# Eleven finished tiles transposed by a transfer of 16-bit halves instead of by TensorE

**Trace summary.** One profiled execution on the slowest core, in us unless ns is written; L12 is line 12 of the kernel. 1 busy time (PEld: TensorE's weight loads), 2 busy tenths in 40 slices (PEclk: granted clock), 3 DMA queues, 4 the chain that ended last, 5 costly groups with the idle time before them and its releaser, 6 DMA issues.

```text
span 388.5 us, 6864 instructions
## 1 busy us (share of the span) xinstructions
PE 364.1 (94%) x2179; PEld 189.6 (49%) x2179; DVE 317.1 (82%) x631; ACT 287.0 (74%) x489; POOL 247.4 (64%) x268
## 2 busy tenths in 40 slices
PE   3998999999999999999999999999999999999940
PEld 1544555555555555555555555555555555555520
DVE  7888788889888778888788888778878888787786
ACT  3666777777788777888887777788888677767743
POOL 1886555555575566656755656878866656588773
PEclk9999999999999999999999999999999999999995
DMA  8757655444555545555423322353332233235304
GB/s 240 174 72 164 128 118 117 100 109 110 120 128 132 111 108 119 122 116 133 84 54 71 68 56 55 67 121 84 84 84 54 54 70 69 54 56 126 92 27 136
DMA packets 118195, 38.68 MB, mean 100 GB/s; under 512 B 84624, under 2 KB 118032, under 8 KB 118160
## 3 DMA queue, kind: packets, MB, share of 16 engines
q1 hardware_dynamic: 117632, 38.00, 45.8%
q10 hardware_dynamic: 528, 0.26, 0.2%
HBM read 13.34 MB, written 4.19 MB: 45 GB/s over the span
## 4 chain that ended last, share of the span: by engine, by line
PE 84%; POOL 4%; DVE 2%; issue 2%; DMA 1%; ACT 0%; DVEq 0%; ACTq 0%; POOLq 0%
PE P_z L334 8%; PE P_z L333 8%; PE P_z L332 8%; PE P_r L332 8%; PE P_r L334 8%; PE P_r L333 8%; PE P_agg L347 4%; PE P_agg L349 4%; PE P_in L334 4%; PE P_in L332 4%; PE P_in L333 4%; PE P_hn L333 4%; PE P_hn L332 4%; PE P_hn L334 4%; PE P_T L363 1%
## 5 line engine op out<-in xcount | busy, mean ns | idle before, releaser
L882 POOL TENSOR_TENSOR e_sb<-z_sb,hT 128x512 f32<-128x512 f32 x80 | 101.8, 1273 | 116.0 <-ACT z_sb L482 116.0
L482 ACT ACTIVATE z_sb<-P_z,bias_rz,scale 128x512 f32<-128x512 f32 x80 | 62.2, 777 | 64.7 <-PE P_z L334 64.4
L890 POOL TENSOR_TENSOR h_parts<-hT,h_parts 128x512 f16<-128x512 f32 x79 | 91.7, 1161 | 12.3 <-ACT h_parts L512 11.5
L616 DVE SCALAR_TENSOR_TENSOR t_sb<-P_hn,scale,r_sb 128x512 f32<-128x512 f32 x80 | 60.1, 751 | 46.7 <-ACT r_sb L491 46.3
L491 ACT ACTIVATE r_sb<-P_r,bias_rz,scale 128x512 f32<-128x512 f32 x80 | 62.2, 778 | 9.4 <-PE P_r L334 6.6
L601 DVE SCALAR_TENSOR_TENSOR P_in<-z_sb,P_in 128x512 f32<-128x512 f32 x80 | 55.5, 694 | 16.1 <-ACT P_in L496 15.8
L496 ACT ACTIVATE P_in<-P_in,columns_sb,scale 128x512 f32<-128x512 f32 x80 | 59.7, 746 | 4.7 <-DVE P_in L622 4.3
L608 DVE SCALAR_TENSOR_TENSOR hT<-P_in,scale,e_sb 128x512 f32<-128x512 f32 x80 | 59.4, 742 | 0.3 <-POOL e_sb L882 0.3
L622 DVE TENSOR_TENSOR P_in<-P_in,t_sb 128x512 f32<-128x512 f32 x80 | 55.3, 691 | 0.2
L627 DVE TENSOR_TENSOR g_lo<-P_agg,g_hi 128x512 f16<-128x512 f32 x80 | 54.5, 681 | 0.8 <-ACT g_hi L503 0.8
L503 ACT CAST g_hi<-P_agg 128x512 f16<-128x512 f32 x80 | 46.2, 578 | 3.5 <-PE P_agg L349 3.5
(11 more groups left out here) (124 smaller groups left out, 702.9 us busy)
## 6 DMA issues: line engine op xcount, KB each, us to landing
adj_sb<-in_adj SPq DMA_DIRECT2D x16, 256.0 KB, 3.2
nodes<-in_x SPq DMA_DIRECT2D x16, 256.0 KB, 3.2
out_h<-nodes SPq DMA_DIRECT2D x15, 256.0 KB, 2.5
hT<-in_xT SPq DMA_DIRECT2D x12, 256.0 KB, 3.1
h_nodes<-h_parts SPq DMA_TRANSPOSE x79, 3.1
raw<-in_xT SPq DMA_DIRECT2D x4, 256.0 KB, 5.3
w_sb<-in_w_T SPq DMA_DIRECT2D x1, 384.0 KB, 3.5
wT_sb<-in_weightT SPq DMA_DIRECT2D x1, 320.0 KB, 4.1
```

The source lines that it names most:

```text
L482: nc.scalar.activation(z_sb[step % 2][:, :], P_z[:, :], ACT.Sigmoid, bias=column(bias_rz, 1), scale=scale_col(step, OUT)).then_inc(s_zsig, 1)
L616: nc.vector.scalar_tensor_tensor(out=t_sb[step % 2][:, :], in0=P_hn[:, :], scalar=scale_col(step, BHN), in1=r_sb[step % 2][:, :], op0=ALU. ...
L882: nc.gpsimd.tensor_tensor(e_sb[step % 2][:, :], z_sb[step % 2][:, :], hT[TILE[step]][:, :], ALU.mult).then_inc(s_e, 1)
L890: nc.gpsimd.tensor_tensor(lo(h_parts[buf(step)]), hT[TILE[step]][:, :], hi(h_parts[buf(step)]), ALU.subtract).then_inc(s_hlo, 1)
```

**Timings so far.**

- time, median of 3 runs: 390.6 us (390.05 to 391.22)
- the profiled execution's own time: 390.26 us, span 388.5 us
- TensorE (PE) busy: 364.1 us, 94%
- VectorE (DVE) busy: 317.1 us, 82%
- ScalarE (ACT) busy: 287.0 us, 74%
- POOL busy: 247.4 us, 64%
- granted TensorE clock, share of full speed: 0.986
- 64 turning transposes of 128x128 fp32: 0.27 us each, start to end
- a scaling `plain<-P_T`, 128x128: 0.38 us on ScalarE
- the adjacency conversion `A<-adj_sb`, 128x512 f32 to f16: 0.42 us on VectorE
- `h_nodes<-h_parts`, the transposing transfer: 3.1 us from issue to landing

**Computes.**

```python
A = (adj != 0).astype(x.dtype)
h = x
for l in range(5):
    m = einsum('bnd,de->bne', h, weight[l])
    agg = einsum('bij,bid->bjd', A, m)
    gi, gh = agg @ w_ih.T + b_ih, h @ w_hh.T + b_hh
    i_r, i_z, i_n = split(gi, 3);  h_r, h_z, h_n = split(gh, 3)
    r, z = sigmoid(i_r + h_r), sigmoid(i_z + h_z)
    n = tanh(i_n + r * h_n)
    h = (1 - z) * n + z * h
return layernorm(x + h * mask[..., None])
```

**Patch.** The state of a finished tile is read as pairs of 16-bit integers. ScalarE copies the upper halves and VectorE the lower halves into two blocks of `split`; one transposing transfer turns the eight 128x128 blocks of 16-bit values into `halves`; POOL writes the upper halves and VectorE the lower halves back, interleaved, into `plain`, which is then the tile in node order. ScalarE scales it in place where it used to scale from PSUM. Ranks 0 to 10 go this way; ranks 11 to 15 still use TensorE. The tables shift: the split starts in slots 24, 27, 30, 33, 36, 51, 53 to 61, the join stands two slots later, and for ranks 5 to 10 scaling, residual, statistics and the second group's norm come two slots later than before, with four columns normalized per slot instead of three in slots 73 to 76.

```diff
@@ -103,24 +104,27 @@
     IDLE_TURNS = 3
-    TURN = {26: 0, 29: 1, 32: 2, 35: 3, 38: 4, 51: 5, 53: 6, 55: 7, 57: 8, 59: 9, 61: 10}
+    SPLIT_UP = {24: 0, 27: 1, 30: 2, 33: 3, 36: 4, 51: 5, 53: 6, 55: 7, 57: 8, 59: 9, 61: 10}
+    BY_TRANSFER = 11
     TURN_EARLY = {77: 11, 78: 12, 79: 13}
     UNSCALE = {27: (0, (0, 1)), 28: (0, (2, 3)), 30: (1, (0, 1)), 31: (1, (2, 3)), 33: (2, (0, 1)), 34: (2, (2, 3)),
                36: (3, (0, 1)), 37: (3, (2, 3)), 39: (4, (0, 1)), 40: (4, (2, 3))}
-    for _rank, _slot in ((5, 52), (6, 54), (7, 56), (8, 58), (9, 60), (10, 62)):
+    for _rank, _slot in ((5, 54), (6, 56), (7, 58), (8, 60), (9, 62), (10, 64)):
         UNSCALE[_slot] = (_rank, (0, 1, 2, 3))
     UNSCALE_LATE = {77: 11, 78: 12, 79: 13}
-    RESIDUAL = {29: 0, 32: 1, 35: 2, 38: 3, 41: 4, 53: 5, 55: 6, 57: 7, 59: 8, 61: 9, 63: 10, 78: 11, 79: 12, 80: 13}
-    STATS = {30: 0, 33: 1, 36: 2, 39: 3, 42: 4, 54: 5, 56: 6, 58: 7, 60: 8, 62: 9, 64: 10}
+    RESIDUAL = {29: 0, 32: 1, 35: 2, 38: 3, 41: 4, 55: 5, 57: 6, 59: 7, 61: 8, 63: 9, 65: 10, 78: 11, 79: 12, 80: 13}
+    STATS = {30: 0, 33: 1, 36: 2, 39: 3, 42: 4, 56: 5, 58: 6, 60: 7, 62: 8, 64: 9, 66: 10}
     NORM_BATCHES = [(0, 5), (5, 11), (11, 14), (14, 16)]
     NORM_BATCH_OF = [b for b, (r0, r1) in enumerate(NORM_BATCHES) for _ in range(r0, r1)]
     CHAIN = {43: (0, 0), 44: (0, 2), 45: (0, 4), 46: (0, 6), 47: (0, 8), 48: (0, 10),
-             65: (1, 0), 66: (1, 2), 67: (1, 4), 68: (1, 6), 69: (1, 8), 70: (1, 10)}
+             67: (1, 0), 68: (1, 2), 69: (1, 4), 70: (1, 6), 71: (1, 8), 72: (1, 10)}
     CHAIN_STAGES = 12
     NORMALIZE = {}
     _counts = {50: 3, 51: 3, 52: 3, 53: 1, 54: 3, 55: 1, 56: 3, 57: 1, 58: 2,
-               72: 3, 73: 3, 74: 3, 75: 3, 76: 3, 77: 4, 78: 3, 79: 2}
+               73: 4, 74: 4, 75: 4, 76: 4, 77: 4, 78: 2, 79: 2}
     _next = 0
     for _slot, _count in _counts.items():
         NORMALIZE[_slot] = range(_next, _next + _count)
...
@@ -193,6 +197,8 @@
         z_sb = [sb(f"z_sb{i}", [128, W]) for i in range(2)]
         t_sb = [sb(f"t_sb{i}", [128, W]) for i in range(2)]
         e_sb = [sb(f"e_sb{i}", [128, W]) for i in range(2)]
+        split = [sb(f"split{i}", [128, 2 * W], u16) for i in range(2)]
+        halves = [sb(f"halves{i}", [128, 2 * W], u16) for i in range(2)]
         plain = [sb(f"plain{i}", [128, W]) for i in range(2)]
         COLS = TILES * PER_TILE
...
@@ -256,6 +265,13 @@
         def loaded(t):
             return raw[t] if t in raw else hT[t]
+        def upper_halves(ap):
+            return ap[:, :].bitcast(u16)[:, 1:2 * W:2]
+        def lower_halves(ap):
+            return ap[:, :].bitcast(u16)[:, 0:2 * W:2]
         def turn_bank(rank):
...
@@ -304,7 +320,18 @@
             load_adjacency(3)
             load_adjacency(4)
             to_nodes(2)
+            def turn_halves(rank):
+                sp.wait_ge(s_split_up, rank + 1)
+                sp.wait_ge(s_split_down, rank + 1)
+                if rank >= 2:
+                    sp.wait_ge(s_join_up, rank - 1)
+                    sp.wait_ge(s_join_down, rank - 1)
+                sp.dma_start_transpose(halves[rank % 2][:, :].rearrange("n (b c) -> n b c", b=2 * PER_TILE),
+                                       split[rank % 2][:, :]).then_inc(s_half[rank % 2], 16)
             for s in range(END + 1):
+                if s - 1 in SPLIT_UP:
+                    turn_halves(SPLIT_UP[s - 1])
                 if s < 3:
                     to_nodes(s + 3)
                 elif s + SPLIT < STEPS:
...
@@ -353,11 +380,10 @@
             def turn(rank):
                 t = RANKED[rank]
                 pe.wait_ge(s_h, done(FINAL[t]))
-                if rank == 0:
-                    pe.wait_ge(s_peaks, len(BATCHES))
-                elif rank in (12, 14):
+                if rank in (12, 14):
                     pe.wait_ge(s_glo, done(STEPS - 2 if rank == 12 else STEPS - 1))
                 else:
+                    pe.wait_ge(s_peaks, len(BATCHES))
                     pe.wait_ge(s_unscaled, {13: 12, 15: 13}.get(rank, rank))
                 for b in range(PER_TILE):
                     mm = nc.tensor.transpose(graph(turn_bank(rank), b), graph(hT[t], b), ident[:, :])
...
@@ -443,8 +469,6 @@
                     else:
                         pe.wait_ge(s_peaks, SPREAD[s])
                     spread(P_T, SPREAD[s])
-                if s in TURN:
-                    turn(TURN[s])
             pe.wait_ge(s_ident, 1)
             spread(P_hn, 0)
...
@@ -528,13 +552,25 @@
                 act.wait_ge(s_fold, l + 1)
                 nc.scalar.activation(u_hi[l][:, :], bank[:, 0:GATES * C], ACT.Copy, scale=omega_u[:, :]).then_inc(s_uhi, 1)
+            def split_up(rank):
+                act.wait_ge(s_h, done(FINAL[RANKED[rank]]))
+                if rank >= 2:
+                    act.wait_ge(s_half[rank % 2], 16 * (rank // 2))
+                nc.scalar.copy(hi(split[rank % 2]), upper_halves(hT[RANKED[rank]])).then_inc(s_split_up, 1)
             def unscale(rank, graphs):
                 t = RANKED[rank]
-                act.wait_ge(s_T, rank + 1)
+                if rank < BY_TRANSFER:
+                    act.wait_ge(s_join_up, rank + 1)
+                    act.wait_ge(s_join_down, rank + 1)
+                    turned = plain[rank % 2]
+                else:
+                    act.wait_ge(s_T, rank - BY_TRANSFER + 1)
+                    turned = turn_bank(rank)
                 if rank >= 2:
                     act.wait_ge(s_total, rank - 1)
                 for b in graphs:
-                    ins = nc.scalar.activation(graph(plain[rank % 2], b), graph(turn_bank(rank), b), ACT.Copy,
+                    ins = nc.scalar.activation(graph(plain[rank % 2], b), graph(turned, b), ACT.Copy,
                                                scale=scale[:, t, MSK + b:MSK + b + 1])
                 if graphs[-1] == PER_TILE - 1:
                     ins.then_inc(s_unscaled, 1)
...
@@ -570,6 +606,8 @@
                     fold_high(P_T, FOLD_HIGH[s])
                 if s in START:
                     scaled_start(START[s])
+                if s in SPLIT_UP:
+                    split_up(SPLIT_UP[s])
                 if s in UNSCALE:
                     unscale(*UNSCALE[s])
                 if s in UNSCALE_LATE:
...
@@ -676,10 +714,22 @@
                 nc.vector.scalar_tensor_tensor(out=u_lo[l][:, :], in0=bank[:, 0:GATES * C], scalar=omega_u[:, :],
                                                in1=u_hi[l][:, :], op0=ALU.mult, op1=ALU.subtract).then_inc(s_ulo, 1)
+            def split_down(rank):
+                dve.wait_ge(s_h, done(FINAL[RANKED[rank]]))
+                if rank >= 2:
+                    dve.wait_ge(s_half[rank % 2], 16 * (rank // 2))
+                nc.vector.tensor_copy(lo(split[rank % 2]), lower_halves(hT[RANKED[rank]])).then_inc(s_split_down, 1)
+            def join_down(rank):
+                dve.wait_ge(s_half[rank % 2], 16 * (rank // 2 + 1))
+                if rank >= 2:
+                    dve.wait_ge(s_total, rank - 1)
+                nc.vector.tensor_copy(lower_halves(plain[rank % 2]), lo(halves[rank % 2])).then_inc(s_join_down, 1)
             def finish(rank, graphs):
                 t = RANKED[rank]
                 dve.wait_ge(s_nodes[t], 16)
-                dve.wait_ge(s_T, rank + 1)
+                dve.wait_ge(s_T, rank - BY_TRANSFER + 1)
                 for b in graphs:
                     ins = nc.vector.scalar_tensor_tensor(out=graph(nodes[t], b), in0=graph(turn_bank(rank), b),
                                                          scalar=scale[:, t, MSK + b:MSK + b + 1], in1=graph(nodes[t], b),
...
@@ -835,6 +885,10 @@
                 if s == 0:
                     adjacency(1)
                     largest(3)
+                if s in SPLIT_UP:
+                    split_down(SPLIT_UP[s])
+                if s - 2 in SPLIT_UP:
+                    join_down(SPLIT_UP[s - 2])
                 candidate(s)
                 if s >= 1:
                     new_state(s - 1)
...
@@ -905,6 +959,12 @@
                                                   columns_sb[:, MASKS + t * PER_TILE:MASKS + (t + 1) * PER_TILE],
                                                   scale[:, t, INV:INV + 1], None, ALU.mult)
                 ins.then_inc(s_scale, 1)
+            def join_up(rank):
+                pool.wait_ge(s_half[rank % 2], 16 * (rank // 2 + 1))
+                if rank >= 2:
+                    pool.wait_ge(s_total, rank - 1)
+                nc.gpsimd.tensor_copy(upper_halves(plain[rank % 2]), hi(halves[rank % 2])).then_inc(s_join_up, 1)
             def residual(rank):
                 t = RANKED[rank]
...
@@ -945,6 +1005,8 @@
                     state_low(s + SPLIT)
                 if s in PRODUCTS:
                     products(PRODUCTS[s])
+                if s - 2 in SPLIT_UP:
+                    join_up(SPLIT_UP[s - 2])
                 if s in RESIDUAL:
```

(4 more changed lines are left out.)

**Outcome.** New time over old: 1.018, so slower.

The changed kernel takes 397.67 us (median of 4 runs, 397.15 to 398.75) beside 390.77 us before (median of 4 runs); the ratio is 1.018 with a 95% interval of 1.017 to 1.020. It is 7 us slower, not 4 us faster. The profiled execution has a span of 396.0 us, against 388.5.

A forecast was written before the change was run, and what follows sets the result against it. TensorE was taken to bound the kernel where the change acts. 390.6 us, less 4.7 for eleven removed turns, plus 1.1 for TensorE stalls, gave 387.0 us, range 385.6 to 390.2.

The forecast's parts named there:

- The gain of the removed turns: On TensorE, eleven tiles no longer turned there save 0.43 us each between matmul starts, 4.7 us in all.
- The copies added to ScalarE and POOL: Per turned tile, one more 128x512 operation each, 0.61 us on ScalarE and 1.16 us on POOL; both engines stay under 53.4 us.
- VectorE's copy priced as a constant 0.42 to 0.68 us: Two more VectorE operations per turned tile, each 0.42 us (adjacency conversion) to 0.68 us (nearest row).
- VectorE's sum of busy time against the length of that stretch: In 248 to 304 us, VectorE's 44.4 us grow to 49.4 to 52.6 us, narrowly under TensorE's 53.4 us.
- The term for TensorE's stalls: Short TensorE waits on VectorE's output g_lo, about a fifth to a quarter of the gain, add 1.1 us.
- The slower case named in the prediction: Copying every second 16-bit half costs VectorE 1.2 us; 58.8 us exceed the second stretch's 56.0, run near 392.5 us; slower: chance 0.13.

**Why the prediction was wrong.**

The prediction was 387.0 us (385.6 to 390.2), faster; the kernel before took 390.77 us and the change made it 397.67 us. The main cause is VectorE's 22 copies of halves: left out, with all else of the change kept, the kernel took 386.03 us. They cost 11.6 us, by waits behind POOL and by their place. With POOL's residual additions (turned tile plus x) moved to other slots, and all copies done where the change has them, it took 388.04 us, so 9.6 of the 11.6 us come from copies that run into a residual, or into what follows it.

- **The gain of the removed turns was right.** A turn was priced by the gap that it makes in TensorE's starts, 0.43 us, so 4.7 us for eleven. Without VectorE's copies the kernel is 390.89 - 386.03 = 4.9 us faster than the kernel before, run beside it, and in each of the eleven slots that held a turn VectorE's reset gate product starts 0.43 to 0.45 us closer to the next one than it did. In the full change it is outweighed: TensorE then loses 11.7 us to waits for VectorE (the term on stalls below), and 390.8 - 4.7 + 11.7 = 397.8 us is within 0.2 us of the time that was measured.
- **The copies added to ScalarE and POOL were no problem.** They were priced at 0.61 and 1.16 us and took 0.63 and 0.76 us. They are all still in the kernel that took 386.03 us.
- **The step that failed is VectorE's copy priced as a constant 0.42 to 0.68 us.** Eleven copies did take 0.41 to 0.55 us. The other eleven took 1.36 to 1.51 us, as each started 0.12 to 0.24 us behind a POOL instruction (nine of them behind a residual, two behind an `e_sb`, POOL's product of the update gate and the old state) and ended 0.28 to 0.32 us after its end. In the stretch with six turned tiles, 248 to 304 us before the change and 250 to 312 us after it, the copies were to cost VectorE 5.0 to 8.2 us and cost 12.4 us (changed kernel, groups of instructions of that stretch; busy us, mean ns):

```profile
L721 DVE COPY split<-hT 128x512 uint16<-128x512 uint16 x6 | 6.5, 1082 | 0.0
L727 DVE COPY plain<-halves 128x512 uint16<-128x512 uint16 x6 | 5.9, 987 | 0.0
```

The Trainium skill, page "SBUF — State Buffer", section "Who interferes with whom", says that VectorE's copies from SBUF to SBUF can use a pair of ports that belongs to GpSimd (POOL) as well, and that whichever of the two issues first holds it for its whole instruction while the other is blocked, not slowed. The long copies agree with that: they end 0.28 to 0.32 us after POOL's instruction does. The recorded starts do not always tell which of the two went first (last section). The blocking also goes the other way: the seven `e_sb` of the changed kernel that are recorded to start while a long copy is in flight take 1.44 to 1.46 instead of 1.27 us.

The kernel before already showed such a wait. The price of 0.42 us was the median of the sixteen adjacency conversions, eleven of which have no POOL instruction beside them. One of the others took 1.12 us: it started 0.43 us behind an `e_sb` and ended 0.29 us after it (kernel before; first the tile view of `A`, least, median and greatest duration in ns, then the timeline, start and duration in us):

```profile
L632 DVE TENSOR_SCALAR A<-adj_sb x16: 415/417/1122, 10.3 to 172.8; 128x512 f16<-128x512 f32 x16
```

```profile
30.14 1.26 POOL L882 TENSOR_TENSOR e_sb<-z_sb,hT 128x512 f32<-128x512 f32 x1
...
30.57 1.12 DVE L632 TENSOR_SCALAR A<-adj_sb 128x512 f16<-128x512 f32 x1
```

- **The second failed step is the test itself: VectorE's sum of busy time against the length of that stretch.** The forecast sum fitted (49.4 to 52.6 of 53.4 us), and even now, at 54.8 of 62 us, VectorE idles 7 us while TensorE waits 5.2. What decides is the order within a step. The loop runs from the candidate (VectorE's sum that goes into the tanh) to tanh, the high part of a later state and the reset gate (ScalarE), then reset (the product with that gate), `g_lo` (the low part of the aggregate) and the next candidate (VectorE). Behind the last copy of the first five tiles the changed kernel runs a few steps whose resets start 4.07 us apart; before the change, with TensorE full and no turn in the step, they start 4.33 us apart. The resets of two such steps, first changed, then before:

```profile
201.78 0.75 DVE L654 SCALAR_TENSOR_TENSOR t_sb<-P_hn,scale,r_sb 128x512 f32<-128x512 f32 x1 [0.48 <-ACT r_sb L515]
...
205.85 0.75 DVE L654 SCALAR_TENSOR_TENSOR t_sb<-P_hn,scale,r_sb 128x512 f32<-128x512 f32 x1 [0.60 <-ACT r_sb L515]
...
198.30 0.75 DVE L616 SCALAR_TENSOR_TENSOR t_sb<-P_hn,scale,r_sb 128x512 f32<-128x512 f32 x1 [0.61 <-ACT r_sb L491]
...
202.63 0.75 DVE L616 SCALAR_TENSOR_TENSOR t_sb<-P_hn,scale,r_sb 128x512 f32<-128x512 f32 x1 [0.61 <-ACT r_sb L491]
```

So the loop has 0.26 us to spare per step, while VectorE waits for the reset gate, some 0.6 us per step, in another part of the loop. The change put the copies between `g_lo` and the candidate: a short one adds 0.34 us there, a long one 1.3 us, and in the slots with two long ones ScalarE's tanh waited 3.2 us. TensorE can run ahead only until its product `P_in` has to wait for the new state of two steps back, whose buffer it takes.
- **The term for TensorE's stalls was mis-sized, and at the wrong output.** The sum allowed 1.1 us for stalls on `g_lo`. TensorE waits 0.7 us for `g_lo` in both traces; its stalls in the changed kernel are 11.7 us, 8.7 of them ahead of `P_in`, for the new state. That is read from the starts of its 128x512 matmuls between 127 and 330 us, by what they lie apart beyond the usual 0.21 to 0.22 us. Without VectorE's copies there are no such gaps, so the stalls account for the 11.6 us.
- **How much is place and how much is waiting can't be split cleanly.** With the copies moved behind the new state, and the residuals left where they were, the copies took 25.8 us in all instead of 20.5, and the kernel 391.41 us, 6.3 us less than with the change. With the residuals moved as well it took 387.76 us, the same as with the residuals moved alone. Either move takes away more than half of the loss; the two savings don't add. What is left in each agrees with TensorE's stalls in its trace, read as above: 2.2 us with the residuals moved, in gaps of at most 0.19 us; 5.4 us with the copies moved; 2.7 us with both, 2.4 of it behind a single copy of 3.62 us (shown below). With the residuals moved, the slots with two copies take 4.7 to 5.2 us, and without copies 4.3 us, so the short copies on the loop are the likely remainder there; no run left them out with the residuals in their new slots.
- **The slower case named in the prediction had the right engine and the wrong reason.** It let every copy cost 1.2 us because reading every second half is slow. That access is not slow: 0.42 us, as the adjacency conversion takes. The mean in the stretch with six tiles came to 1.03 us (12.4 / 12), through waits. Its 392.5 us does not follow from its own sum either, as 2.8 us over the old length of the stretch make 393.4 us; and by that sum the copies as measured (44.4 + 12.4 = 56.8 of 56.0 us) would have cost 0.8 us, where the kernel lost 6.9.

**What to carry to other kernels.**

Before putting a copy on VectorE, ask which POOL instruction runs in that moment, not only how busy VectorE is: in this kernel a copy of 0.42 us became 1.4 us where a POOL addition of 1.27 us had just started, and moving most of those additions by one or two slots gave back 9.6 us. Then ask which engine waits for the instruction behind it: with 20.5 us of copies ahead of the candidate the kernel took 397.67 us, with 25.8 us of them at the place where VectorE waits anyway 391.41 us. One line with a least and a greatest duration of 410 and 1423 ns for the same shape is the sign to look for; the kernel before had one, with 415 and 1122 ns.

**What was not expected of the hardware.**

- A VectorE instruction that waits in this way counts as busy in the profile. The changed kernel's VectorE shows 334.7 us busy, 17.6 more than before, and no idle time ahead of its copies; the wait is seen only in their duration.
- The recorded start does not always decide who goes first. A copy that starts at 258.48 us, 0.11 us behind a normalization on POOL, takes 0.43 us, and that normalization 0.69 instead of 0.45 us.
- With the residuals moved and the copies behind the new state, one copy took 3.62 us, and TensorE lost 2.4 us behind it: POOL's `e_sb` ended 0.98 us after the copy's start, and two more POOL instructions went by before it (timeline of that kernel):

```profile
273.28 1.26 POOL L936 TENSOR_TENSOR e_sb<-z_sb,hT 128x512 f32<-128x512 f32 x1
273.56 3.62 DVE L721 COPY split<-hT 128x512 uint16<-128x512 uint16 x1
274.51 1.15 POOL L944 TENSOR_TENSOR h_parts<-hT,h_parts 128x512 f16<-128x512 f32 x1
275.62 1.26 POOL L973 TENSOR_TENSOR nodes<-plain,nodes 128x512 f32<-128x512 f32 x1
276.87 1.31 POOL L979 TENSOR_SCALAR nodes<-nodes,rstd,shift 128x128 f32<-128x128 f32 x2
```

In the other long copies the copy goes first as soon as the running POOL instruction has ended. Why it did not here stays open.
